# Attention layer 2 of an audio tower: both its ends clip by clip, its keys and queries in three blocks

**Trace summary.** One profiled execution on the slowest core, in us unless ns is written; L12 is line 12 of the kernel. 1 busy time (PEld: TensorE's weight loads), 2 busy tenths in 40 slices (PEclk: granted clock), 3 DMA queues, 4 the chain that ended last, 5 costly groups with the idle time before them and its releaser, 6 DMA issues.

```text
span 1664.2 us, 40058 instructions
## 1 busy us (share of the span) xinstructions
PE 1595.8 (96%) x15578; PEld 1329.8 (80%) x15579; DVE 839.1 (50%) x2244; ACT 638.5 (38%) x1855; POOL 386.1 (23%) x433
## 2 busy tenths in 40 slices
PE   9999999999999999999988999999978999989997
PEld 5888888888888788888847999999946777756766
DVE  4546556555555567777662222222215667653331
ACT  1555555555555444444412333323212333323223
POOL 1101101101111336775460000000053454311110
PEclk9999999999999999999989999999968999989999
DMA  7200000000000200000025555555530010000000
GB/s 180 98 1 2 1 2 1 2 1 2 1 1 1 115 2 21 21 21 21 23 73 182 174 170 171 174 179 174 171 122 20 21 38 22 21 5 18 18 26 13
DMA packets 52647, 96.09 MB, mean 58 GB/s; under 512 B 13921, under 2 KB 38934, under 8 KB 51678
## 3 DMA queue, kind: packets, MB, share of 16 engines
q1 hardware_dynamic: 40222, 81.69, 15.3%
q0 software_dynamic: 12288, 12.44, 2.9%
HBM read 76.93 MB, written 16.88 MB: 56 GB/s over the span
## 4 chain that ended last, share of the span: by engine, by line
PE 87%; POOL 4%; DVE 4%; issue 2%; ACT 2%; DMA 1%; ACTq 0%; SPq 0%; POOLq 0%; DVEq 0%
PE ps L617 78%; PE ps L721 3%; PE ps L573 1%; ACT region L1399 1%; POOL rstd L1997 1%; DVE region L1654 1%; PE ps L859 1%; PE ps L906 1%; POOL routed_rows L2044 1%; POOL region L2022 1%; PE ps L988 1%; PE ps L574 0%; PE ps L1030 0%; DVE stats L1466 0%; PE ps L814 0%
## 5 line engine op out<-in xcount | busy, mean ns | idle before, releaser
L617 PE MATMUL ps<-region 32*125 32x125 f32 (+8 forms) x8856 | 759.3, 294 | 18.2 <-ACT region L1399 8.0
L617 PEld LDWEIGHTS ps<-region 32*125 32x125 f32 (+7 forms) x8856 | 658.0, 170 | 109.8 <-issue 70.2
L617 PE MATMUL ps<-xT,region 96*128 96x125 f32 (+3 forms) x2240 | 354.0, 313 | 3.4 <-DVE region L1920 2.3
L617 PEld LDWEIGHTS ps<-xT,region 96*128 96x128 f32 (+3 forms) x2240 | 272.3, 187 | 68.8 <-issue 56.8
L1996 POOL TENSOR_TENSOR rstd<-mv,cst 125x4 f32<-125x4 f32 x48 | 9.6, 199 | 791.2 <-DVE mv L1470 779.2
L1381 ACT ACTIVATE region<-ps 128x768 f32<-128x768 f32 x70 | 56.7, 810 | 223.9 <-PE ps L617 223.9
L1236 ACT ACTIVATE region<-ps,mneg 125x125 f32<-125x125 f32 x384 | 135.0, 385 | 8.1 <-DVE mneg L1516 8.1
L617 PE MATMUL ps<-region,xT 96*125 96x384 f32 (+1 forms) x384 | 124.0, 445 | 0.0
L1243 ACT COPY region<-ps 125x375 f32<-125x375 f32 x128 | 54.1, 475 | 179.8 <-PE ps L721 179.8
L1808 DVE TENSOR_SCALAR region<-ps,colsm 64x128 f32<-64x128 f32 x72 | 28.9, 401 | 163.2 <-PE ps L574 163.2
L617 PE MATMUL ps<-xT,w_l 96*128 96x125 f32 x768 | 106.7, 282 | 1.8 <-ACT xT L1272 1.8
(11 more groups left out here) (220 smaller groups left out, 1956.9 us busy)
## 6 DMA issues: line engine op xcount, KB each, us to landing
region<-in_m SPq DMA_DIRECT2D x73, 576.0 KB, 3.7
region<-routed_rows SPq DMA_DIRECT2D x74, 96.0 KB, 2.9
expert_rows<-region SPq DMA_DIRECT2D x70, 96.0 KB, 2.3
region<-in_a SPq DMA_DIRECT2D x2, 2880.0 KB, 9.3
region<-in_m SPq DMA_DIRECT2D x1, 4608.0 KB, 14.9
out<-region SPq DMA_DIRECT2D x8, 357.0 KB
region<-in_f SPq DMA_DIRECT2D x1, 1344.0 KB, 12.2
w_l<-in_w SPq DMA_DIRECT2D x1, 1152.0 KB, 25.7
```

Of the source, the lines that this page charges most:

```text
L617: return nc.tensor.matmul(o, lhsT, rhs, start=first, stop=last)
```

**Timings so far.**

| what | value |
|---|---|
| median time (metric) | 1667.33 us |
| the profiled execution's own time, its span | 1666.04 us, 1664.2 us |
| TensorE busy over the span | 1595.8 us (96%) |
| VectorE, ScalarE, GpSimd busy | 50%, 38%, 23% |
| granted clock of TensorE, 1232 to 1252 us | 0.50 |
| granted clock, 1256 to 1260 and 1280 to 1460 us | 1.00 |
| granted clock, 1268 to 1272 and 1272 to 1276 us | 0.76, 0.50 |
| granted clock, 1484 to 1488, 1488 to 1492, 1492 to 1496 us | 0.64, 0.50, 0.58 |
| TensorE busy, 1320 to 1440 us | 120 of 120 us |
| TensorE busy, 1540 to 1580 us (last layer) | 38.01 of 40 us |

**Task.**

```python
h = h + _L0_ffn_ref(_layernorm(h), ...)     # routed experts, top 2 of 8
h = h + _L1_attn_ref(_layernorm(h), ...)    # layer 2
h = h + _L1_ffn_ref(_layernorm(h), ...)

def _L1_attn_ref(x, Wq, Wk, Wv, Wo, anchor_w, anchors, lam):   # H = 6 heads of HD = 32
    q = (x @ Wq.T).reshape(b, t, H, HD).transpose(0, 2, 1, 3)
    ...                                                        # k and v alike
    scores = jnp.einsum('bhqd,bhkd->bhqk', q, k) * scale
    anchor_h = jnp.einsum('hde,he->hd', anchor_w, anchors)
    anchor_sim = jnp.einsum('bhtd,hd->bht', q, anchor_h)
    scores = scores + (lam[None, :, None] * anchor_sim)[..., None]
    attn = jax.nn.softmax(scores, axis=-1)
    out = jnp.einsum('bhqk,bhkd->bhqd', attn, v)
    return out.transpose(0, 2, 1, 3).reshape(b, t, d) @ Wo.T

def _L1_ffn_ref(...):                       # 768 hidden units; 6 class rows of a clip apart
    patch_out = _gelu(patch_tokens @ moe0_W1 + moe0_b1) @ moe0_W2 + moe0_b2
    ...                                     # two experts and a gate for each class row
```

**Modification.** First boundary: the first group is gathered clip by clip (both experts of a clip in a row), mixed, measured, given its deviation and normalized clip by clip on VectorE, each with a semaphore of its own; 18 filler matmuls in front become 15. The second group is normalized on VectorE instead of GpSimd. Layer 2's keys and queries: the columns of the weights are put in another order, so that heads 4 and 5 of keys and queries form one block of 128 columns; three blocks (128 each) take the place of four (128, 64, 128, 64), with one more copy on ScalarE. Second boundary: the rows of the last layer's first group are turned during clip 31, and its hidden units come before the last clip's output projection, which goes to another bank. In the last layer the first rows out wait for each block of gelu rather than for all six, and the class rows are put in another order around the last class units. Several tiles move to other columns.

```diff
-                def other_keys():
-                    projected(5, D, 1).then_inc(b_k, 1)
+                def last_heads():
+                    projected(5, T, 256).then_inc(b_k, 1)
                 def queries():
-                    projected(7, 0, 0)
-                    projected(7, 0, 1).then_inc(b_q, 1)
+                    projected(7, 0, 0).then_inc(b_q, 1)
...
-                for _ in range(18):
+                for _ in range(15):
                     mm(ps[:, 1, 0:512], ident, cst[:, 0:512])
...
+                    if c == CLIPS - 1:
+                        pe.wait_ge(b_ve, CLIPS)
+                        pe.wait_ge(b_qe, CLIPS)
+                        turned(0, FIRST_TURNED)
+                    if c == CLIPS:
+                        pe.wait_ge(s_f1, 32)
+                        pe.wait_ge(b_e, CLIPS)
+                        pe.wait_ge(b_mc, CLIPS)
+                        pe.wait_ge(s_hup, 3 * CLIPS - 1)
+                        units(0)
                     if c:
                         out_projected(c - 1)
...
             def rows_out(g, b):
                 wait(pe, s_ft, g * NB + b - 1)
                 for j in range(FJ):
+                    if b == 0:
+                        pe.wait_ge(s_fg, g * FJ + j + 1)
                     last = mm(ps[0:T, 6 + b % 2, 0:D], actF[:, j, b * T:(b + 1) * T],
                               f2[:, j * D:(j + 1) * D], j == 0, j == FJ - 1)
...
-                pe.wait_ge(s_fg, g * FJ + FJ)
                 for b in range(NB):
                     rows_out(g, b)
...
-            class_rows(0)
+            class_rows(0, range(3))
             class_units(4)
+            class_rows(0, range(3, FJ))
             pe.wait_ge(s_cg, NEXP)
-            class_rows(1)
+            class_rows(1, range(FJ)).then_inc(s_cy, 1)
...
-                    last.then_inc(b_ke, 1)
+                    nc.scalar.copy(QT45[:, c % 2, :], ps[64:128, 5, T:2 * T]).then_inc(b_ke, 1)
...
-                    nc.scalar.copy(QT2[:, 0, :], ps[:, 7, 0:T])
-                    nc.scalar.copy(QT2[0:64, 1, :], ps[0:64, 7, T:2 * T]).then_inc(b_qe, 1)
+                    nc.scalar.copy(QT2, ps[:, 7, 0:T]).then_inc(b_qe, 1)
...
-                mix(0, 0)
-                mix(0, 1)
-                gather_rows(1)
-                measure(norm2(0), hid_of(0))
+                wait(dve, s_xn, norm2(0) - 1)
+                first_mixed(0)
+                first_mixed(1)
+                first_applied(0)
+                first_mixed(2)
+                first_applied(1)
                 for c in range(CLIPS + 1):
                     g, i = divmod(c, NB)
+                    if c == 3:
+                        apply(norm2(1), hid_of(1), lambda b: xn1(1)[0:T, b, :])
                     if c < CLIPS:
                         maxima(c)
                         maxima_copied(c)
+                    else:
+                        rows_turned(0, FIRST_TURNED)
+                    if c == 0:
+                        first_mixed(3)
+                        gather_rows(1)
+                        first_applied(2)
+                    if c == 1:
+                        first_applied(3)
                     if c:
                         heads_normalized(c - 1)
...
+                    if c == CLIPS:
+                        group_normalized(0)
                     if c:
                         heads_added(c - 1)
...
+                for b in range(NB):
+                    for k in range(2):
+                        gather_one(k, b)
+                    if b:
+                        first_deviation(b - 1)
```

More of the change, by code:

```diff
@@ L213, in build @@
         PT1 = region3[:, 3530:5030].rearrange("p (h q) -> p h q", h=12)
[L215 to L221, removed]
+        QT2 = region3[:, 11800:11925]
+        QT45 = region3[0:64, 0:250].rearrange("p (b q) -> p b q", b=2)
+        KT2 = region3[:, 12050:12550].rearrange("p (b m k) -> p b m k", b=2, m=2)
+        V2 = region3[:, 12550:12934].rearrange("p (b x) -> p b x", b=2)
+        PT2 = region3[:, 12934:13684].rearrange("p (h q) -> p h q", h=6)
+        MT2 = region3[:, 4660:4910].rearrange("p (m q) -> p m q", m=2)
+        RC2 = region3[:, 4910:5160]
+        OT2 = region3[:, 5160:5410].rearrange("p (m q) -> p m q", m=2)
         MN2 = region3[:, 4400:4656].rearrange("p (m j x) -> p m j x", m=2, j=4)
@@ L313, in build @@
         s_rstd = sem("reciprocal_deviations_ready")
+        s_var2 = sem("a2_first_clips_measured")
+        s_rstd2 = sem("a2_first_clips_deviations")
+        s_xn2 = sem("a2_first_clips_normalized")
         s_res = sem("bias_added_to_residual")
@@ L426, in build, with out_bank @@
         KINDS = dict(own=0, route=1, next=2)
+        FIRST_TURNED = (5, 7)
+        def out_bank(c):
+            return 7 if c == CLIPS - 1 else 4
         def norm1(which, g):
@@ L975, in routed_layer, with turned, units @@
                 busy(18)
+            def turned(g, banks=(0, 1)):
+                pe.wait_ge(s_xn, NORMS[3] + g + 1)
+                for k, c, w in ((banks[0], 0, 128), (banks[1], 128, 64)):
+                    for b in range(NB):
+                        last = nc.tensor.transpose(ps[0:w, k, b * T:(b + 1) * T],
+                                                   xn[0:T, b, c:c + w], ident[0:T, 0:T])
+                last.then_inc(s_lx, 1)
+            def units(g):
+                pe.wait_ge(s_lxd, g + 1)
+                for j in range(FJ):
+                    mm(ps[:, j, 0:GT], f1a[:, j * 128:(j + 1) * 128], xT128[:, :], True, False)
+                for j in range(FJ):
+                    p = 64 * (j % 2)
+                    mm(ps[:, j, 0:GT], f1b[p:p + 64, j * 128:(j + 1) * 128], xT64[p:p + 64, :],
+                       False, True).then_inc(s_fh, 1)
             def second_layer():
@@ L983, in rows_turned @@
                 def rows_turned(c):
-                    pe.wait_ge(s_xn, norm2(c // NB))
+                    if c < NB - 1:
+                        pe.wait_ge(s_xn2, c + 1)
+                    else:
+                        pe.wait_ge(s_xn, norm2(c // NB))
                     wait(pe, b_ve, c)
@@ L990, in rows_turned, with projected @@
                                         ident[0:T, 0:T]).then_inc(b_x, 1)
[L992 to L997, removed]
+                def projected(bank, at, c):
+                    o = ps[:, bank, at:at + T]
+                    mm(o, wa[:, c:c + 128], xa, True, False)
+                    return mm(o, wb[:, c:c + 128], xb, False, True)
                 def first_keys(c):
                     pe.wait_ge(b_xe, c + 1)
-                    projected(5, D, 0)
-                def other_keys():
-                    projected(5, D, 1).then_inc(b_k, 1)
+                    projected(5, 0, 128)
+                def last_heads():
+                    projected(5, T, 256).then_inc(b_k, 1)
                 def queries():
-                    projected(7, 0, 0)
-                    projected(7, 0, 1).then_inc(b_q, 1)
+                    projected(7, 0, 0).then_inc(b_q, 1)
                 def values(c):
@@ L1013, in values, with queries_of @@
                     mm(ps[0:T, 5, 0:D], xb, wb[:, 2 * D:3 * D], False, True).then_inc(b_v, 1)
+                def queries_of(c, p, m):
+                    return QT45[p:p + SLOT, c % 2, :] if m else QT2[p:p + SLOT, :]
                 def scores_of(c):
@@ L1022, in scores_of @@
                         p = SLOT * j
-                        last = mm(ps[0:T, j, m * T:(m + 1) * T], QT2[p:p + SLOT, m, :], KT2[p:p + SLOT, c % 2, m, :])
+                        last = mm(ps[0:T, j, m * T:(m + 1) * T], queries_of(c, p, m), KT2[p:p + SLOT, c % 2, m, :])
                     last.then_inc(b_s, 1)
@@ L1040, in scores_turned @@
                             p = SLOT * j
-                            mm(ps[0:T, j, m * T:(m + 1) * T], KT2[p:p + SLOT, c % 2, m, :], QT2[p:p + SLOT, m, :],
+                            mm(ps[0:T, j, m * T:(m + 1) * T], KT2[p:p + SLOT, c % 2, m, :], queries_of(c, p, m),
                                True, False)
@@ L1066, in out_projected @@
                     wait(pe, b_mc, min(c + 2, CLIPS))
-                    mm(ps[0:T, 4, 2 * T:2 * T + D], OT2[:, 0, :], wo[0], True, False)
-                    mm(ps[0:T, 4, 2 * T:2 * T + D], OT2[:, 1, :], wo[1], False, True).then_inc(b_y, 1)
-                for _ in range(18):
+                    o = ps[0:T, out_bank(c), 2 * T:2 * T + D]
+                    mm(o, OT2[:, 0, :], wo[0], True, False)
+                    mm(o, OT2[:, 1, :], wo[1], False, True).then_inc(b_y, 1)
+                for _ in range(15):
                     mm(ps[:, 1, 0:512], ident, cst[:, 0:512])
@@ L1073, in second_layer @@
                 first_keys(0)
-                other_keys()
+                last_heads()
                 queries()
@@ L1107, in _ @@
             second_layer()
[L1109 to L1130, removed]
             def rows_out(g, b):
@@ L1138, in rows_out, with group_ended @@
                 last.then_inc(s_fy, 1)
```

(121 more changed lines are left out.)

**Estimate beforehand.** TensorE was taken to bound the kernel where the change acts. The terms 20 (first boundary) + 13 (loop) + 10 (second boundary) + 6 + 1.6 (last layer) gave about 50 us: 1617 us, predicted as 1618 us, range 1605 to 1635.

**Effect.** Change in run time: -3.1%.

The changed kernel takes 1615.95 us in the median (four runs, 1609.82 to 1626.52) against 1667.67 us before (four runs, one more than in the table): a ratio of 0.9688, 95% interval 0.9635 to 0.9741. That is 51.7 us or 3.1% less, near the middle of the range given.

A forecast was written before the change was run, and what follows sets the result against it.

The forecast's parts named there:

- Loop, 13 us forecast: Layer 2's clip loop: four of eight query passes go, counted as 13 us rather than 17 because VectorE is pressed.
- about 0.55 us in each of 31 clips: Clip loop: removing four of eight query passes, which together take 1.28 us, saves about 0.55 us per clip.
- hid in a wait for the maxima: Clip loop: the wider block costs nothing extra because it hides in the wait for the maxima.
- VectorE presses in clips that mix: Clip loop: VectorE is pressed in clips that mix, so the gain counts as 13 us, not 17.
- First boundary, 20 us forecast: Start of layer 2: 11 us from an earlier first turn, about 7 from the clock, about 2 from the second group.
- The earlier start: Start of layer 2: handling rows by clip puts the first turn near 1219.5 us instead of 1230.48, 11 us.
- The second group's wait: First boundary: the 6.84 us wait loses about 2 us, since VectorE normalizes faster but mixes in the same place.
- the clock should stay at 1.00: First boundary: with the shorter filler ending near 1216.9 us, 22 us of work formerly at 0.50 give back about 7.
- Second boundary, 10 us forecast: End of layer 2: the next turn, 1500.47 us before, moves by about 10 us; hidden units start some 7 us earlier.
- half of 10.79 us: Second boundary: the first hidden units run at the full clock and so take half of their former 10.79 us.
- Last layer, 7.6 us forecast: Last layer: seven of eight gelu waits filled, 6 us, plus the 1.6 us wait before the last class rows.
- The way to a slower kernel: Every clip and both ends: VectorE's delayed maxima lose 1 us per clip, clock falls; about 1690 us; chance of slower 0.02.

The follow-up runs named there:

- second profiled execution of the changed kernel: The changed kernel measured once more with nothing altered, against the kernel before run beside it: 1617.24 us (1605.55 to 1623.95), ratio 0.9673.

**Why the prediction was right, and where three of its terms were off.**

**The cause.** The 51.7 us come from four separate things, all on TensorE's path: fewer passes in every clip, 20.4 us; the first boundary, 8.7 to 19.4 us from the first filler to the turning of clip 4, by what the clock did; the second boundary, at the end of layer 2, 7.9 to 8.7; the waits of the last layer, 7.6 to 9.3. Put back alone, the four blocks made the kernel 1633.38 us, the first boundary by group 1627.75, the last layer's waits 1622.69 and the second boundary 1618.84, against 1615.95. In the second profiled execution of the changed kernel the parts, each measured against the kernel with that part put back, add up to 20.4 + 14.4 + 7.9 + 9.3 = 52.0 us; that execution was 51.3 us shorter than before from the first filler on (460.35 against 409.04). The medians by themselves say less: put back one at a time, the parts cost 17.4, 11.8, 6.7 and 2.9 us, 38.9 of the 51.7, and by the ratios, against the second measurement of the changed kernel, about 45 of 55. Each carries an interval of about 8 us, which is wide enough for the rest; the sum of 52.0 therefore rests on the stretches of single traces.

**The parts were the right ones; that the sum came within about 1 us was luck.** It put 20 us on the first boundary, 13 on the loop, 10 on the second boundary and 7.6 on the last layer. In the second profiled execution these were 14.4, 20.4, 7.9 and 9.3: the errors met.

- Loop, 13 us forecast, 20.4 measured. The step "about 0.55 us in each of 31 clips" was too small. From the queries' start to the scores behind the values it took 1.96 us before and 1.20 after, and a steady clip 7.19 and 6.42 us: 0.77. The block widened from 64 to 128 columns cost nothing that shows, as forecast, but not because it hid in a wait for the maxima: the trace before has no such wait in the steady loop, and from the start of the maxima's turn to the scores behind the block it takes 0.9 us in both. That VectorE presses in clips that mix was right: TensorE waits there for the maxima, 3.2 us in six waits, and a clip of four takes 7.19 us still; with the four blocks back the wait is absent.
- First boundary, 20 us forecast, 8.7 to 19.4 measured. The earlier start was sized well: the first turn came 15.07 and 14.65 us after the first filler instead of 26.63, where 11 us were forecast. The second group's wait was 2.1 us shorter than with GpSimd's normalization on the changed loop (5.53 against 7.61), where 2 were forecast. The step that failed is "the clock should stay at 1.00": in the changed kernel it fell for some 31 us behind a gap of 1.96 us between the fillers and the first clip, and for some 17 behind one of 1.53 us. It fell once more behind the second group's wait of 5.53 us, which the sum left out of account. In two traces, one with 18 fillers and one with the last layer's waits put back, it held up to that wait; the stretch took 45.2 and 45.5 us, and the full 19.4 us were had. The gap of 1.96 us has a cause of its own in the trace: the first clip's deviation is there at 1224.91 us, but VectorE mixes the second clip first and normalizes the first one only from 1226.96 us. No run tried the other order.
- Second boundary, 10 us forecast, 7.9 to 8.7 measured. The first hidden units came 7.3 us earlier, 14.1 us behind the turning of clip 31 instead of 21.4, where 7 were forecast. They ran at the full clock, but took 7.98 us, not half of 10.79: the trace before has the clock back at 1.00 from 1496 us on, so only part of the 10.79 us ran at 0.50, and its later groups, at 1.00 throughout, take 7.91 us for the same units. The step that failed is "half of 10.79 us".
- Last layer, 7.6 us forecast, 7.6 to 9.3 measured with the waits put back. A group takes 16.55 us (1487.90 to 1504.45) instead of 17.8, 1.25 us less, of which the wait accounts for 0.99. The rest lies at the same place: the rows out begin 0.91 us behind the start of the turn instead of 2.07, and are 0.10 us shorter.

**The way to a slower kernel** was VectorE late in every clip and a low clock at both ends. It rested on VectorE being half idle, which is its share over the whole span; over 1320 to 1440 us of the trace before it was busy 82.24 of 120 us. It also had VectorE carry the normalizations of every clip, but only those of the first two groups of layer 2 moved there; from the third on GpSimd still does them. What came of it: VectorE is late in six clips, one of four while groups are being mixed, by 0.55 us each, and the clock fell at the first end only.

**What to carry to other kernels.**

Price a removed group of passes by the steady period of the loop, from the start of the block to the start of what follows, not by the share of a merged line; then look which engine had slack in that period, since it becomes the next wait. A gap between a filler and the first real work is a risk: of five traces with a gap of 1.5 to 2.5 us the clock fell in four, and in the one without a gap it held. Three filler matmuls more put the first turn 0.4 to 0.9 us later, and in the one execution profiled the stretch took 45.2 us instead of 50.4 or 56.1. Where several parts are changed at once, put each back alone and read the stretch it acts on, because four executions of one kernel differed here by up to 18 us.

**What the runs showed of the hardware that was not expected.**

Gaps of 1.53, 1.55, 1.96 and 2.49 us between the fillers and the first clip were each followed by a fall of the granted clock from 1.00 to 0.50 (1.2 GHz); a gap of 1.74 us was not, nor was the one start without a gap. Each is one profiled execution. What came behind each gap was much alike, so neither the gap's length nor the work alone decided it. The longer wait for the second group, 4.8 to 7.6 us, was followed by a fall in every trace.

The Trainium skill, in "TensorE: Matmul & The Clock Gate", Part 1, says that the monitor of activity runs freely, unaligned to the kernel, and that the moment of change differs from run to run. The runs agree so far as they go: behind a gap of 1.53 us the clock fell, and behind one of 1.74 us it did not.

The low stretch behind the fillers differed too, some 31 us in one execution and 17 in another of the same kernel. The eight executions of the changed kernel lie between 1605.55 and 1626.52 us, at mean clocks of 0.989 and 0.973 for these two. The clock also dipped in layers that were not changed: in three of the eight traces it fell between 500 and 600 us (0.83 to 0.85 from 550 to 600), and these three reach the first filler at 1212 to 1214 us, the other five at 1201 to 1205 us.
